# Graph attention over 4096 nodes: matrix products as warm-up, and a new order of the lead-in's splits

## What was changed

The warm-up in front of the transposes of `x` becomes 8 fp32 products of the unit matrix with itself instead of 10 transposes, and 4 more such products stand between the transposes of quarter 0 and those of quarter 1. On ScalarE `x_high(2)` and `xwT_high(1)`, and on VectorE `do_x_low(2)` and `split_xwT(1)`, leave the lead-in and go into slots of the first pair: `xwT_high(1)` behind the first relu and `split_xwT(1)` behind the first masked pass, `x_high(2)` two slots ahead of `x_high(3)`, `do_x_low(2)` in the slot that `do_x_low(3)` had, and `do_x_low(3)` two slots later.

```diff
-        WARM_UP = 10
+        WARM_UP = 8
+        KEEP_WARM = 4
...
             pe.wait_ge(ident_ready, 1)
             for k in range(WARM_UP):
-                nc.tensor.transpose(score_ps[:, 1, 0:P], ident[:, :], ident[:, :])
+                nc.tensor.matmul(score_ps[:, 1, 0:P], ident[:, :], ident[:, :], start=True, stop=True)
             make_xT(0)
+            for k in range(KEEP_WARM):
+                nc.tensor.matmul(score_ps[:, 1, 0:P], ident[:, :], ident[:, :], start=True, stop=True)
             make_xT(1)
...
             x_high(1)
             xwT_high(0)
             xT_high(1)
-            x_high(2)
-            xwT_high(1)
...
                     if isinstance(j, int) and j == 0 and r == 9:
                         xwT_high(2)
                         xwT_high(3)
+                    if isinstance(j, int) and j == 0 and r == 2:
+                        xwT_high(1)
                     if isinstance(j, int) and j == 0 and r in (3, 5):
                         xT_high(2 + r // 4)
-                    if isinstance(j, int) and j == 0 and r == 7:
-                        x_high(3)
+                    if isinstance(j, int) and j == 0 and r in (5, 7):
+                        x_high(r // 2)
...
             do_x_low(1)
             split_xwT(0)
             split_xT(1)
-            do_x_low(2)
-            split_xwT(1)
...
                     do_last_leaky(j, r)
+                    if isinstance(j, int) and j == 0 and r == 3:
+                        split_xwT(1)
                     if isinstance(j, int) and j == 0 and r in (4, 6):
                         split_xT(r // 2)
-                    if isinstance(j, int) and j == 0 and r == 8:
-                        do_x_low(3)
+                    if isinstance(j, int) and j == 0 and r in (8, 10):
+                        do_x_low(r // 2 - 2)
                     if isinstance(j, int) and j == 0 and r == 11:
                         split_xwT(3)
```

## The computation

```python
hw = hidden[None, :, :] * W[:, None, :]
e = jnp.einsum('knd,md->knm', hw, hidden) + b[:, None, None]
e = jax.nn.leaky_relu(e, negative_slope=0.2)
alpha = jnp.where(adj == 1, e[0], -9e15)        # adj == 2, 3, 4: e[1], e[2], e[3]
alpha = jax.nn.softmax(alpha, axis=-1)
x = layernorm(x + alpha @ hidden)
```

## The kernel as it stood

| | before |
|---|---|
| time, median of 3 runs | 489.96 us (489.67 to 490.46) |
| the profiled execution's own time | 489.36 us |
| its span, first to last instruction | 487.5 us |
| TensorE busy | 466.4 us (96%) |
| ScalarE busy | 440.7 us (90%) |
| VectorE busy | 417.2 us (86%) |
| GpSimd busy | 395.6 us (81%) |

### Its profile

How to read it: one execution, slowest core, us unless ns; L and a number is a source line. 1 busy time by engine, 2 the same in 40 slices (tenths; PEclk the granted TensorE clock), 3 DMA queues, 4 the chain that set the end, 5 groups by cost and what they waited for, 6 DMA issues and landing times.

```text
span 487.5 us, 12917 instructions
## 1 busy us (share of the span) xinstructions
PE 466.4 (96%) x3891; PEld 357.9 (73%) x3891; DVE 417.2 (86%) x859; ACT 440.7 (90%) x559; POOL 395.6 (81%) x327
## 2 busy tenths in 40 slices
PE   6889999999999999999999999999999999999984
PEld 4367777777777777777777777777777777777773
DVE  5989988888898888889888888988888998888883
ACT  5888999999999999999999999999999999999992
POOL 2768888998888898888889888888988888898720
PEclk9999999999999999999999999999999999999999
DMA  7954433344443234444233444433344433340000
GB/s 258 408 196 175 173 114 114 137 177 177 172 177 110 97 153 177 177 172 168 102 112 156 177 173 176 156 112 113 157 177 172 177 138 113 121 165 5 0 13 15
DMA packets 12304, 71.51 MB, mean 147 GB/s; under 512 B 1792, under 2 KB 7936, under 8 KB 7936
## 3 DMA queue, kind: packets, MB, share of 16 engines
q1 hardware_dynamic: 11616, 71.31, 38.9%
q10 hardware_dynamic: 672, 0.00, 0.1%
HBM read 69.21 MB, written 2.10 MB: 146 GB/s over the span
## 4 chain that ended last, share of the span: by engine, by line
issue 47%; POOL 38%; PE 6%; DVE 3%; ACT 2%; POOLq 2%; DMA 1%; ACTq 0%; DVEq 0%
POOL mask L346 21%; POOL probs L352 14%; PE work_ps L532 2%; POOL var_eps L357 1%; PE work_ps L505 1%; DMA x<-in_x 1%; POOL row_max L369 1%; PE work_ps L534 1%; POOL rstd L360 1%; PE work_ps L427 1%; ACT relu L663 1%; DVE probs L829 1%; DVE xT_lo L761 0%; DVE xwT_lo L770 0%; ACT probs L689 0%
## 5 line engine op out<-in xcount | busy, mean ns | idle before, releaser
L352 POOL TENSOR_TENSOR probs<-probs,relu 128x1024 f32<-128x1024 f32 x93 | 220.1, 2366 | 51.1 <-ACT relu L663 50.4
L532 PE MATMUL work_ps<-xparts,probT_hi 128*128 128x257 f16 x1024 | 196.0, 274 | 2.0 <-DVE probT_lo L814 1.0
L814 DVE SCALAR_TENSOR_TENSOR probT_lo<-work_ps,probT_hi 128x512 f16<-128x512 f32 x256 | 174.9, 683 | 21.6 <-ACT probT_hi L700 15.6
L534 PE MATMUL work_ps<-xparts,probT_lo 128*128 128x129 f16 x1024 | 184.1, 218 | 0.0
L700 ACT ACTIVATE probT_hi<-work_ps 128x512 f16<-128x512 f32 x256 | 151.9, 593 | 24.1 <-PE work_ps L505 12.8
L505 PEld LDWEIGHTS work_ps<-ident,probs 128*128 128x128 f32 x1024 | 126.7, 140 | 48.1 <-issue 1.2
L346 POOL TENSOR_SCALAR mask<-adj 128x1024 bf16<-128x1024 int32 x128 | 150.0, 1174 | 14.3 <-DMA adj<-in_adj 11.8
L505 PE MATMUL work_ps<-ident,probs 128*128 128x128 f32 x1024 | 153.4, 273 | 0.5 <-DVE probT_lo L814 0.5
L689 ACT ACTIVATE probs<-probs,shift 128x1024 f32<-128x1024 f32 x128 | 146.3, 1144 | 0.0
L663 ACT ACTIVATE relu<-probs,relu_bias 128x1024 f32<-128x1024 f32 x124 | 142.0, 1145 | 0.6
L861 DVE CUSTOM_DVE_ANT_0 probs<-score_ps,mask,chunk_max 128x1024 f32<-128x1024 f32 x93 | 118.3, 1272 | 0.0
(11 more groups left out here) (66 smaller groups left out, 201.9 us busy)
## 6 DMA issues: line engine op xcount, KB each, us to landing
adj<-in_adj SPq DMA_DIRECT2D x30, 2048.0 KB, 7.3
adj<-in_adj SPq DMA_DIRECT2D x4, 1024.0 KB, 12.8
x<-in_x SPq DMA_DIRECT2D x4, 512.0 KB, 8.4
out<-normed SPq DMA_DIRECT2D x32, 64.0 KB, 1.5
w_col<-in_L_gnn_W ACTq DMA_DIRECT2D x1, 2.0 KB, 4.6
b_all<-in_L_gnn_b ACTq DMA_DIRECT2D x1, 2.0 KB, 6.7
```

Source lines behind the costliest of these rows:

```text
L352: nc.gpsimd.tensor_tensor(part, part, relu[:, c % 2, :], ALU.add).then_inc(leaky_ready, 1)
L532: nc.tensor.matmul(mixed_ps[:, 0:2 * D + 1], hi, xparts[:, m, 0:2 * D + 1], start=(m == 0), stop=False, skip_group_check=True)
L534: last = nc.tensor.matmul(mixed_ps[:, D:2 * D + 1], lo, xparts[:, m, D:2 * D + 1], start=False, stop=(m == TILES - 1), skip_group_check=True)
L814: nc.vector.scalar_tensor_tensor(out=probT_lo[:, g % 4, :], in0=trans_ps[:, g % 3, :], scalar=PROB_SCALE, in1=probT_hi[:, g % 4, :], op0=A ...
```

## A guess before measuring

TensorE sets the pace from about 31 us, its last lead-in gap waiting for a VectorE masked pass. Two VectorE gaps, 0.7 + 0.5 = 1.2 us, on 490.0 us gave 491.2 us; predicted 491.1 us, within 489.1 to 492.1.

## Timing with the edit

About level: a run takes 0.23% more time than it did.

The change makes the kernel 0.23% slower, a small loss but clear of the noise: 490.90 us (20 runs, 490.24 to 491.68) against 489.84 us (20 runs, 488.88 to 490.46), a ratio of 1.0023 with a 95% interval of 1.0016 to 1.0030, that is 1.06 us. The two profiled executions differ by 1.32 us (490.68 against 489.36), their spans by 1.4 us (488.9 against 487.5).

The account below looks back on a forecast made before the run.

Parts of the forecast that it names:

- The pace of TensorE and the awaited pass: TensorE, busy 126.75 of 128 us from 112 to 240 us: shifting its last lead-in gap (30.04 us) moves the end about equally.
- The warm-up: Lead-in: first x transposes from 1.97 to about 1 us, VectorE's splits 0.6 us earlier; mask at 12.41 us still holds scores.
- The first gap of 0.7 us: VectorE before the first masked pass: free at 13.40 us, it waits for ScalarE's relu, which ends at 14.1 us.
- The second gap, estimated at 0.5 us: VectorE idles as third quarter's scores wait for the moved second split and ScalarE's moved piece precedes their relu; 0.5 us.
- Where the split work comes back: VectorE: the moved split work returns behind the fourth pass and in front of the pass TensorE awaits; nothing is removed.
- The other side: No second gap and earlier first softmax: TensorE's gap at 30.04 us closes by 0.65 us, about 489.2 us; faster 0.22.

## Afterwards

### Why it came out slower, and what of the prediction held

**The main cause.** TensorE sets the pace from about 31 us on, and it starts on that stretch when VectorE has done the second masked pass of tile 1, here called the awaited pass. The change removes no work; it moves two splits of 1.2 us each from in front of VectorE's first masked pass to places behind it, before the awaited pass. VectorE cannot use the room: it idles 1.22 us for the first relu, where it had splits to do, and 0.73 us for the third. (Of the 1.22 us about 0.6 only use up that the new warm-up lets its splits start earlier.) So VectorE begins the third pass 0.28 us later than before (20.79 against 20.51 us) with one split less done, and that split now stands in front of the awaited pass (27.08 us). The awaited pass begins at 30.01 instead of 28.70 us, TensorE's last gap of the lead-in ends 1.31 us later, and the profiled execution is 1.32 us longer; the medians differ by 1.06 us. All profiled executions follow this one pass. Slot 8 in the table is the place between the third and the fourth masked pass, where one of the splits of x stands; the ratio is to the kernel before, measured beside each:

| kernel | VectorE idle up to masked pass 1 and before pass 3 | x split in slot 8 | awaited pass begins at | that execution | median (ratio) |
|---|---|---|---|---|---|
| before | none | 1.54 us | 28.70 us | 489.36 us | 489.84 us |
| the change | 1.22 + 0.73 us | 1.44 us | 30.01 us | 490.68 us | 490.90 us (1.0023) |
| new warm-up alone | none | 1.85 us | 28.87 us | 489.89 us | 489.83 us (0.9998) |
| moved splits alone | 0.83 + 0.73 us | 1.42 us | 30.06 us | 490.62 us | 491.79 us (1.0041) |
| the same again | 1.31 + 0.72 us | 1.91 us | 31.07 us | 491.92 us | 491.27 us (1.0031) |
| change, x quarter 2's split put back | 0.54 + 0.59 us | 2.20 us | 29.81 us | 490.94 us | 490.80 us (1.0013) |
| change, second scaled split put back | 1.18 us, none | 1.68 us | 29.84 us | 490.82 us | 489.67 us (1.0009) |
| change, x quarter 3's split taken behind the awaited pass | 1.20 + 0.73 us | 1.44 us | 28.77 us | 490.15 us | 490.15 us (1.0007) |

The difference between the execution and the awaited pass is 460.56 to 461.13 us in all but the last row (461.38), where TensorE waits 0.46 us once more at 47.88 us. The last row is the test: both gaps stay, only that pass comes earlier, and 0.75 us of the loss are back.

**The forecast as a whole.** The prediction added two gaps on VectorE, 0.7 + 0.5 us, to 491.2 us and gave 491.1; 490.90 us were measured. The way and the mechanism were right.

**The pace of TensorE and the awaited pass.** The prediction said that what delays TensorE's last gap of the lead-in moves the end by about as much. Right: a shift of 1.31 us at the awaited pass became 1.32 us at the end of the profiled execution, and TensorE's busy time from 112 to 240 us did not change.

**The warm-up: transposes down to about 1 us, splits 0.6 us earlier, nothing gained.** The sizes were right where TensorE was already fast: 1.09 us, and 0.72 us for the first split (8.56 to 7.84). That it brings nothing by itself is right too, since the first scores wait for the mask until 12.26 us and the earlier start only lengthened VectorE's gap. With the warm-up alone the kernel took 489.83 us against 489.91, though in its profiled execution the transposes still took 1.93 us, so that this trace does not show the earlier start. What the prediction did not see: with the splits moved, the warm-up can matter. The splits no longer stand between the first scores and the first pass, so a slow TensorE reaches that pass; with the old transposes as warm-up the first relu came at 13.55 us in one execution and at 13.03 in another, and the first of these was 1.30 us longer. The moves with the old warm-up cost 0.41% and 0.31% in two measurements, the whole change 0.23%; that such executions make this difference fits, but it is not shown, since only these two left a trace.

**The first gap of 0.7 us.** The prediction had the relu end at 14.1 us and VectorE free at 13.40 us. Right: the pass began at 14.10 us as foreseen, 0.7 us after the 13.40 us at which VectorE took up the first of the moved splits before.

**The second gap, estimated at 0.5 us.** The prediction had the third quarter's scores wait for the moved second split. The mechanism held, the size was 0.73 us. Its first reason is the one that counts: with the second scaled split put back the gap is gone. ScalarE's moved piece in front of the relu was named as a second reason; it holds the relu back by no more than 0.18 us (the third chunk's scores are done at 18.88 + 0.59 = 19.47 us, the relu begins at 19.65). With the scaled split put back it was in the same place and there was no gap; with x quarter 2's split put back it was gone from there and the gap was still 0.59 us. The 0.7 + 0.73 us, less 0.1 us that the slot-8 split took less than before (1.44 against 1.54), make 1.33 us; 1.31 were measured.

**Where the split work comes back.** The prediction put it behind the fourth pass. Only one split came back there (27.08 us); the scaled one stands directly behind the first pass (15.25 us). For the sum this makes no difference, as both places lie in front of the awaited pass.

**What the prediction left out: the wait in slot 8.** The split there reads both its inputs from SBUF and meets GpSimd's masks. In the six profiled executions in which it began in front of the last mask, it ended 1.07 to 1.08 us after the mask in progress, whenever it began (21.59 to 22.07 us), and the last mask then took 2.08 to 2.11 us instead of 1.1. In the other two the mask began no later than the split (both at 22.18 us; 22.29 against 22.59), and the split ended 1.08 us after that mask, about 1 us later. So in these executions a small delay up to slot 8 was either taken up by this wait or cost about a whole mask. In the changed kernel the split began 0.32 us in front of the last mask (22.00 against 22.32 us); that no further 0.9 us came on top there, an estimate from the 2.20 us execution (24.38 - 23.44), is luck as far as the prediction goes.

**The other side, that an earlier first softmax closes TensorE's gap.** It did not happen: the exponentials of tile 0 began at 24.87 us instead of 24.71, and the gap grew from 0.65 to 1.12 us.

**What stays open.** The share of the first gap alone is not shown by a time. With the split of x quarter 2 put back in front of the first pass, the third pass came only 0.18 us later with one split more done, but the split then in slot 8 came behind the last mask, took 2.20 us, and the time stayed at 490.80 us. Without that wait the awaited pass would have come at about 28.9 us, an estimate (29.81 us less the 0.94 us by which the slot-8 split ended later than with the change). Which runs of a kernel have that collision, and when TensorE becomes fast in each, is known for the profiled executions only.

### What to carry to other kernels

Moving work from in front of a step gains only if what that step waits for comes earlier too: look first at which engine ends its wait, and whether the moved work was filling that wait. Where an engine has no gaps up to the point that the bottleneck waits for, a gap that a new order opens is paid there, unless a later wait takes part of it up (here 1.31 us were paid for 0.7 + 0.73; with the second scaled split put back, 0.40 us gained at the third pass were 0.17 at the awaited one). The work that leaves the front must go behind that point, not just behind the next step, and into a place where the engine has room: behind the awaited pass the split of x quarter 3 brought back 0.75 of 1.06 us and made a new wait of 0.46 us. For a change of a few tenths of a per cent, take the time of the profiled execution and the start of the one awaited instruction side by side; here their difference stayed within 0.6 us over seven executions, where with x quarter 2's split put back the median alone (490.80 us) hid that the first gap had shrunk.

### What the runs showed of the hardware

- **VectorE and GpSimd held each other up on one kind of split.** The split that reads x and its high part, both in SBUF, takes 1.22 us with GpSimd idle, 1.42 to 2.20 us in slot 8 beside GpSimd's masks, and 2.47 us beside its addition. Splits that read one operand from PSUM took 1.21 to 1.28 us, beside the same masks as well. The Trainium skill, "SBUF — State Buffer", section "Who interferes with whom", says that a VectorE instruction with two SBUF inputs contends with a GpSimd instruction that reads SBUF, that this is an exclusive lock on shared ports, and that the order of issue decides who blocks. The traces agree: the split of 2.20 us ended 1.08 us after the mask beside it, and where the split came first, the mask behind it took 2.08 to 2.11 us instead of 1.1.
- **TensorE's first microseconds run at half speed, and the step comes at another time in each execution.** Eight transposes took 1.97 us at first and 1.03 us later, in about the ratio of the levels 1.2 and 2.4 GHz. With 8 fp32 products in front, back to back from 1.56 us, those of quarter 0 took 1.09 us in two executions, 1.25 us in one, and 1.92 and 1.93 us in two others. The views print a granted clock of 1.00 for every stretch of the lead-in, but for the first microseconds the trace has no clock record at all: the record begins, at full speed, at 4.50, 4.71, 5.54, 6.90 and 7.64 us with the new warm-up and at 10.96, 11.74 and 13.01 us with the old, and the durations change at these same moments. The Trainium skill, "TensorE: Matmul & The Clock Gate", Part 1, section "What's actually happening", says that the throttled state is the default and that activity ends it. The rows agree: TensorE is at work from 1.56 us on, and the step comes at 4.50 us at the earliest.
